# Layer norm behind a pair's copies, masked minima, and seven transposes per unit of scores

## What was changed

Queries get the factor -1/8 through their weights and bias, so the smallest masked score becomes the exponent's bias directly: the row maxima become minima with a mask of +3e38, and the small multiplication behind them goes. ScalarE waits per head instead of per slot. An odd head's keys are taken in swapped blocks of 64, in the scores by a reversed view and in V by a copy of h with swapped blocks that GpSimd makes once per group; a V block is then six products of 256 columns in place of three of 512. The two half-filled 128x128 blocks of a slot's two heads thereby lie side by side and are transposed as one. VectorE copies both halves of that block, ScalarE 384 columns instead of 448. On VectorE the steps of the next group's layer norm (and SiLU) stand behind the second copy of the unit instead of ahead of the first, and the task "tx" goes from unit 1 to unit 2.

```diff
-MASKED = -3.0e38
+MASKED = 3.0e38
...
+PROBS_OFF = ((0, 2 * KEYS[0]), (KEYS[0], 2 * KEYS[0] + KEYS[1]))
...
+        def by_window(a):
+
+            return a.rearrange("p (c k) -> p c k", k=WINDOW)
+
+        def by_half(a):
+
+            return a.rearrange("p (b c k) -> p b c k", c=2, k=WINDOW)
+
+        def swapped(a):
+
+            return by_half(a)[:, :, ::-1, :]
...
-        TASKS = {0: (("v", 0, 2), ("v", 0, 3)), 1: (("v", 0, 4), ("tx", 1, 0)), 2: (("v", 0, 5), None),
+        TASKS = {0: (("v", 0, 2), ("v", 0, 3)), 1: (("v", 0, 4), None), 2: (("v", 0, 5), ("tx", 1, 0)),
...
+            def swap_h(it):
+
+                pool.wait_ge(h_ready, it + 1)
+                pool.sem_inc(pool_passed, 1)
+                for dst, src in ((hs_hi, h_hi), (hs_lo, h_lo)):
+                    last = pool.tensor_scalar(swapped(dst[:, :]), by_half(src[:, :].bitcast(F32)), 1.0, 1.0, ALU.mult,
+                                              ALU.mult)
+                last.then_inc(hs_ready, 1)
...
+                if u == SWAP_AT and not last:
+                    swap_h(it + 1)
...
-            pool.memset(probs[:, :, :, KEYS[0]:SEQ], 0.0).then_inc(zeros_ready, 1)
+            for b in range(2):
+                pool.memset(probs_t[HEAD_DIM:P, b, 0, PT_FROM:P], 0.0)
+                last = pool.memset(probs_t[0:HEAD_DIM, b, 1, PT_FROM:P], 0.0)
+            last.then_inc(zeros_ready, 1)
+            pool.wait_ge(zeros_ready, 1)
+            swap_h(0)
...
-                    pe.wait_ge(h_ready, it + 1)
+                    pe.wait_ge(hs_ready, it + 1)
                     b, at = i % 4, W_V + i // 4 * 512
                     cols = slice(b * P, (b + 1) * P)
-                    split_product(pe, ps[:, :], (h_hi[:, cols], h_lo[:, cols]),
-                                  w_parts(at, 512)).then_inc(v_done, 1)
+                    for odd in range(2):
+                        hi, lo = ((h_hi, h_lo), (hs_hi, hs_lo))[odd]
+                        dst, w, w_low = (m.rearrange("p (n d) -> p n d", d=HEAD_DIM)[:, odd::2, :] for m in (
+                            ps[:, :], w_hi[:, at:at + 512], w_lo[:, at:at + 512]))
+                        last = split_product(pe, dst, (hi[:, cols], lo[:, cols]), (w, w_low))
+                    last.then_inc(v_done, 1)
...
-                            last = pe.matmul(s_ps[b][hd][:, M_OFF[i]:M_OFF[i] + KEYS[i]], q[head, queries],
-                                             k[head, keys], start=n == 0, stop=n == 2)
+                            dst, own = s_ps[b][hd][:, M_OFF[i]:M_OFF[i] + KEYS[i]], k[head, keys]
+                            if hd:
+                                dst, own = by_window(dst), by_window(own)[:, ::-1, :]
+                            last = pe.matmul(dst, q[head, queries], own, start=n == 0, stop=n == 2)
...
+                own = probs[:, s % 4, :]
                 for hd in range(2):
-                    for n, j in enumerate((1, 0)):
-                        for i in (1, 0):
-                            last = pe.transpose(s_ps[b][hd][:, SEQ * n + P * i:SEQ * n + P * (i + 1)],
-                                                probs[:, s % 4, hd, SEQ * i + P * j:SEQ * i + P * (j + 1)],
-                                                ident[:, :])
+                    if hd:
+                        pe.transpose(s_ps[b][1][:, 0:P], own[:, P:2 * P], ident[:, :])
+                    for n, j, i in ((0, 1, 1), (1, 0, 1), (1, 0, 0)):
+                        at = PROBS_OFF[hd][i] + (P * j, (P * (1 - j), WINDOW)[1 - i])[hd]
+                        last = pe.transpose(s_ps[b][hd][:, SEQ * n + P * i:SEQ * n + P * (i + 1)],
+                                            own[:, at:at + P], ident[:, :])
                     last.then_inc(t_done, 1)
...
-                act.wait_ge(neg_ready, g + 1)
                 for hd in heads:
+                    act.wait_ge(min_done, g * 2 + hd + 1)
                     for i in range(2):
                         n = 2 * hd + i
-                        a = probs[:, s % 4, hd, SEQ * i:SEQ * i + KEYS[i]]
-                        last = act.activation(a, a, ACT.Exp, bias=neg_max[:, s % 4, n:n + 1], scale=SCALE,
+                        a = probs[:, s % 4, PROBS_OFF[hd][i]:PROBS_OFF[hd][i] + KEYS[i]]
+                        last = act.activation(a, a, ACT.Exp, bias=row_min[:, s % 4, n:n + 1], scale=-1.0,
                                               accum_out=row_sum[:, s % 4, n:n + 1])
...
-                act.copy(probs_t[:, b, 0, PT_FROM:], s_ps[b][0][:, PT_FROM:]).then_inc(pt_ready[0], 1)
+                act.copy(probs_t[:, b, 0, P:], s_ps[b][0][:, P:]).then_inc(pt_ready[0], 1)
...
+            act.wait_ge(wq_scaled, 1)
...
-                            out=probs[:, s % 4, hd, SEQ * i:SEQ * i + KEYS[i]],
-                            in0=s_ps[s % 2][hd][:, M_OFF[i]:M_OFF[i] + KEYS[i]], in1=mask[:, M_OFF[i]:M_OFF[i] + KEYS[i]], scale=1.0,
-                            scalar=MASKED, op0=ALU.add, op1=ALU.max,
-                            accum_out=row_max[:, s % 4, 2 * hd + i:2 * hd + i + 1])
-                    last.then_inc(max_done, 1)
-                dve.wait_ge(max_done, g * 2 + 2)
-                dve.tensor_scalar(neg_max[:, s % 4, :], row_max[:, s % 4, :], -SCALE, None,
-                                  ALU.mult).then_inc(neg_ready, 1)
+                            out=probs[:, s % 4, PROBS_OFF[hd][i]:PROBS_OFF[hd][i] + KEYS[i]],
+                            in0=s_ps[s % 2][hd][:, M_OFF[i]:M_OFF[i] + KEYS[i]], in1=mask[:, hd, M_OFF[i]:M_OFF[i] + KEYS[i]], scale=1.0,
+                            scalar=MASKED, op0=ALU.add, op1=ALU.min,
+                            accum_out=row_min[:, s % 4, 2 * hd + i:2 * hd + i + 1])
+                    last.then_inc(min_done, 1)
...
-                dve.tensor_copy(probs_t[:, b, 1, PT_FROM:], s_ps[b][1][:, PT_FROM:]).then_inc(pt_ready[1], 1)
+                dve.tensor_copy(probs_t[:, b, 1, P:], s_ps[b][1][:, P:])
+                for hd in range(2):
+                    half = slice(hd * HEAD_DIM, (hd + 1) * HEAD_DIM)
+                    last = dve.tensor_copy(probs_t[half, b, hd, PT_FROM:P], s_ps[b][1][half, PT_FROM:P])
+                last.then_inc(pt_ready[1], 1)
...
+                if not (first and u == 0):
+                    probs_t_out(n * 2 - 2, 0)
+                if not (last and u == PAIRS - 1):
+                    evacuate(("k", *pair_after(it, u)))
+                    evacuate(("q", *pair_after(it, u)))
+                reciprocals(n * 2, 2 * u)
+                if not (first and u == 0):
+                    probs_t_out(n * 2 - 1, 1)
...
                     silu(it + 1)
-                if not (first and u == 0):
-                    probs_t_out(n * 2 - 2, 0)
-                if not (last and u == PAIRS - 1):
-                    evacuate(("k", *pair_after(it, u)))
-                    evacuate(("q", *pair_after(it, u)))
-                reciprocals(n * 2, 2 * u)
-                if not (first and u == 0):
-                    probs_t_out(n * 2 - 1, 1)
...
+            dve.tensor_scalar(bias_q[:, :], bias[:, B_QKV:B_QKV + PAIRS], -SCALE, None, ALU.mult)
...
+            dve.wait_ge(wg_in, 16)
+            dve.tensor_scalar(w_raw[:, W_G:W_G + PAIRS * P], w_raw[:, W_G:W_G + PAIRS * P], -SCALE, None,
+                              ALU.mult).then_inc(wq_scaled, 1)
```

More of the change, by code:

```diff
@@ L78, in preln_block @@
         half_b1 = sb("half_b1", [P, 1])
+        bias_q = sb("bias_q", [P, PAIRS])
         w_hi = sb("w_hi", [P, N_W], F32R)
@@ L83, in preln_block @@
         late_raw = sb("late_raw", [P, N_W - W_O])
-        probs = work[:, 0:8 * 512].rearrange("p (r h c) -> p r h c", r=4, h=2)
+        probs = work[:, 0:8 * 512].rearrange("p (r c) -> p r c", r=4)
         probs_t = work[:, 8 * 512:12 * 512].rearrange("p (r h c) -> p r h c", r=2, h=2)
         ident = sb("ident", [P, P])
-        mask = sb("mask", [P, sum(KEYS)])
+        mask = sb("mask", [P, 2, sum(KEYS)])
         stats = sb("stats", [P, BLOCKS, 6])
@@ L101, in preln_block @@
         h_lo = sb("h_lo", [P, GROUP], F32R)
+        hs_hi = sb("hs_hi", [P, GROUP], F32R)
+        hs_lo = sb("hs_lo", [P, GROUP], F32R)
         q_hi = sb("q_hi", [P, GROUP], F32R)
@@ L111, in preln_block @@
         y = sb("y", [P, GROUP])
-        row_max = sb("row_max", [P, 4, 4])
-        neg_max = sb("neg_max", [P, 4, 4])
+        row_min = sb("row_min", [P, 4, 4])
         row_sum = sb("row_sum", [P, 4, 4])
@@ L133, in preln_block @@
         consts_ready = sem("consts_ready")
+        wq_scaled = sem("wq_scaled")
         zeros_ready = sem("zeros_ready")
@@ L144, in preln_block @@
         m2_done, h_hi_ready, h_ready = sem("m2_done"), sem("h_hi_ready"), sem("h_ready")
+        hs_ready = sem("hs_ready")
         q_done, q_hi_ready, q_ready = sem("q_done"), sem("q_hi_ready"), sem("q_ready")
@@ L148, in preln_block @@
         s_done = sem("s_done")
-        max_done, neg_ready = sem("max_done"), sem("neg_ready")
+        min_done = sem("min_done")
```

(30 more changed lines are left out.)

## What the kernel has to compute

```python
h = silu(ln(x) @ W1.T + b1) @ W2.T + b2
q, k, v = split(h @ Wg.T + bg)                  # 16 heads of 64
dots = einsum('bhid,bhjd->bhij', q, k) / 8
dots = where(j >= i + 64, -inf, dots)
x = x + (softmax(dots) @ v) @ Wo.T + bo
x = x + gelu(ln(x) @ w1 + b1) @ w2 + b2
```

## Baseline

| | us |
|---|---|
| time before, median of 3 runs (1231.76 to 1233.32) | 1232.54 |
| the profiled execution's own time | 1232.24 |
| its span | 1230.5 |
| TensorE matmuls busy | 1188.3 (97%) |
| ScalarE busy | 1019.4 (83%) |
| VectorE busy | 987.4 (80%) |
| GpSimd busy | 806.5 (66%) |
| from 100 to 1070 us (970.00): TensorE busy | 956.79 |

### Its profile

The page is one execution under the profiler, slowest core; times in us unless marked ns, Lnnn a source line. Parts: engine busy times, 40 slices in busy tenths (PEclk is TensorE's granted clock), DMA queues, the critical chain, the costliest instruction groups (busy, mean ns, idle before and its releaser), DMA issues.

```text
span 1230.5 us, 32493 instructions
## 1 busy us (share of the span) xinstructions
PE 1188.3 (97%) x9460; PEld 933.8 (76%) x9460; DVE 987.4 (80%) x3620; ACT 1019.4 (83%) x3030; POOL 806.5 (66%) x1421
## 2 busy tenths in 40 slices
PE   6899999999999999999999999999999999988998
PEld 3787778787777777777877777777878787766776
DVE  5788888888888888888887888787888888866996
ACT  3898888898888888888888888888888888876886
POOL 5576757666666767676666667666767676673553
PEclk9999999999999999999999999999999999999999
DMA  7000000000000000000000000000000000000111
GB/s 226 2 2 2 2 0 0 0 0 0 0 0 0 0 0 0 0 0 0 0 0 0 0 0 0 0 0 0 0 0 0 0 0 1 1 2 9 34 43 52
DMA packets 12352, 11.55 MB, mean 9 GB/s; under 512 B 544, under 2 KB 10016, under 8 KB 12192
## 3 DMA queue, kind: packets, MB, share of 16 engines
q1 hardware_dynamic: 12320, 11.16, 3.0%
HBM read 6.96 MB, written 4.19 MB: 9 GB/s over the span
## 4 chain that ended last, share of the span: by engine, by line
PE 69%; DVE 17%; ACT 7%; issue 4%; POOL 1%; DMA 1%; DVEq 0%; SPq 0%; POOLq 0%; ACTq 0%
PE bank L469 14%; PE bank L457 13%; PE bank L488 13%; PE bank L169 10%; PE bank L171 9%; PE bank L170 9%; DVE work L822 5%; DVE xn L810 5%; ACT work L633 5%; DVE o_lo L792 1%; DVE k_lo L793 1%; ACT work L663 1%; DVE work L871 1%; DVE neg_max L829 1%; ACT k_hi L624 1%
## 5 line engine op out<-in xcount | busy, mean ns | idle before, releaser
L303 POOL TENSOR_SCALAR work<-work,inv_sum 128x192 f32<-128x192 f32 (+1 forms) x1024 | 440.7, 452 | 336.9 <-DVE inv_sum L834 335.3
L633 ACT ACTIVATE work<-work,neg_max 128x192 f32<-128x192 f32 (+1 forms) x1024 | 483.4, 475 | 155.9 <-DVE neg_max L829 155.9
L822 DVE CUSTOM_DVE_ANT_0 work<-bank,mask 128x192 f32<-128x192 f32 (+1 forms) x1024 | 338.1, 385 | 71.9 <-PE bank L457 56.6
L469 PE MATMUL bank<-ident,work 128*128 128x128 f32 x2048 | 272.1, 276 | 1.0 <-DVE row_max L822 1.0
L469 PEld LDWEIGHTS bank<-ident,work 128*128 128x128 f32 x2048 | 228.8, 140 | 53.4 <-issue 34.0
L488 PE MATMUL bank<-work,v 128*64 128x256 f32 (+1 forms) x2048 | 222.0, 358 | 4.0 <-ACT o_f L624 3.4
L633 ACT ACTIVATION_READ_ACCUMULATOR work<-work,neg_max 128x1 f32 x1024 | 195.7, 191 | 0.0
L488 PEld LDWEIGHTS bank<-work,v 128*64 128x64 f32 x2048 | 140.8, 136 | 60.4 <-issue 8.7
L314 POOL TENSOR_TENSOR o_lo<-o_f,o_hi 128x512 fp32r<-128x512 f32 x128 | 165.4, 1292 | 10.7
L457 PE MATMUL bank<-k_hi,q_hi 64*128 64x192 f32 (+1 forms) x1024 | 155.8, 301 | 0.2 <-DVE q_lo L793 0.2
L871 DVE COPY work<-bank 128x448 f32<-128x448 f32 x256 | 154.1, 602 | 0.6 <-PE bank L469 0.6
(11 more groups left out here) (99 smaller groups left out, 2161.9 us busy)
## 6 DMA issues: line engine op xcount, KB each, us to landing
out<-x_all SPq DMA_DIRECT2D x16, 256.0 KB, 2.3
work<-in_wgt SPq DMA_DIRECT2D x1, 1536.0 KB, 6.8
x_all<-in_x SPq DMA_DIRECT2D x2, 256.0 KB, 5.1
late_raw<-in_wot SPq DMA_DIRECT2D x1, 512.0 KB, 7.8
late_raw<-in_fw SPq DMA_DIRECT2D x2, 256.0 KB, 8.0
work<-in_w1t SPq DMA_DIRECT2D x1, 64.0 KB, 2.6
work<-in_w2t SPq DMA_DIRECT2D x1, 64.0 KB, 3.0
bias<-in_biases SPq DMA_DIRECT2D x1, 16.0 KB, 2.7
```

Of the source, the lines that this page charges most:

```text
L303: last = pool.tensor_scalar(a, a, inv_sum[:, s % 4, 2 * hd + i:2 * hd + i + 1], 1.0, ALU.mult, ALU.mult)
L469: last = pe.transpose(s_ps[b][hd][:, SEQ * n + P * i:SEQ * n + P * (i + 1)], probs[:, s % 4, hd, SEQ * i + P * j:SEQ * i + P * (j + 1)], i ...
L633: last = act.activation(a, a, ACT.Exp, bias=neg_max[:, s % 4, n:n + 1], scale=SCALE, accum_out=row_sum[:, s % 4, n:n + 1])
L822: last = dve.tensor_tensor_reduce(out=probs[:, s % 4, hd, SEQ * i:SEQ * i + KEYS[i]], in0=s_ps[s % 2][hd][:, M_OFF[i]:M_OFF[i] + KEYS[i]], ...
```

## Expected

TensorE was taken to bound the attention part; 1232.5 - 28 (transposes) - 16 (gap) + 2 (V) + 3 (start) = 1193.5 us, with a little given back to new waits 1195 us, 8 in 10 between 1184 and 1209 us.

## Measured

Faster: a run takes 3.2% less time than it did.

The changed kernel took 1193.24 us, median of 4 runs (1192.54 to 1193.48), against 1232.93 us for the kernel before beside it: a ratio of 0.9676, 95% interval 0.9659 to 0.9693, 39.7 us less. A second set on another occasion gave 0.9662 (0.9646 to 0.9678). The kernel before took from 1232.9 to 1236.2 us on the different occasions, so what follows compares ratios, or traces with traces.

A forecast was written before the change was run, and what follows sets the result against it.

The forecast's parts named there:

- Two transposes fewer per unit: Attention units on TensorE: two of sixteen transposes removed, 0.109 us each, 0.22 us a unit, 28 us less over 128 units.
- the assumption that each unit is bounded by TensorE's list to its end: Attention part: units follow almost without a gap, 7.91 us each, so whatever shortens TensorE's list comes off the end.
- The gap in unit 1: Unit 1 loses about 1.07 us against 7.91 us; closing this gap saves about 16 us over 15 groups.
- The reason for that gap: Unit 1's V block waits for the keys' low part, which VectorE makes only behind the layer norm.
- The minima, forecast as VectorE's own gain: VectorE loses the small multiplication and exponentials start per head; counts only where TensorE waits, no size in the sum.
- VectorE's extra copies fit into idle time: VectorE's extra copies, like GpSimd's swap, should fit into idle time; nothing added to the sum.
- V in six products: V block: six products of 256 columns take 0.71 us against 0.70 to 0.72 us for three; up to 2 us over 128 blocks.
- the other side that the forecast named: Strided V products no faster than 512-column ones, 0.23 us each: 89 us more, about 1282 us; slower given 0.07.
- The start: Kernel start: scaling query weights ahead of ScalarE's first copy and the first swap cost an estimated 3 us.

## Afterwards

### Why the prediction was right, and where two of its terms were not

The forecast was 1195 us; 1193.24 us was measured. The main cause of the gain has two halves, told apart by putting one transpose per slot back into the changed kernel, so that TensorE again does sixteen in a unit (one pair of heads for two sequences): TensorE's shorter list gave 17 to 19 us by the timed runs (20.3 us in the trace), shorter waits of TensorE, most of all for VectorE, gave the rest, 22.5 us in the trace. The whole gain hangs on the small multiplication being gone from VectorE's loop; with it added back, its result unused, the kernel took 1235.24 us, as long as before; about half of that loss is VectorE's added time, the other half a pause at the start of each pass of its loop from the second on.

- **Two transposes fewer per unit, forecast 28 us.** Mis-sized: 17 to 19 us by the timed runs. In most units the size is right, 0.20 to 0.22 us. In unit 1 nothing is gained, since TensorE there waits 0.21 us for GpSimd, which starts 0.27 us later with the moved norm than without it, and in unit 5, which ends in a wait for VectorE, 0.13 us. The step that failed is the assumption that each unit is bounded by TensorE's list to its end.
- **The gap in unit 1, where TensorE's V block waited for VectorE's low part of the keys, forecast 16 us.** Right in size: at eight transposes unit 1 went from 9.41 to 7.92 us, of which 0.44 us is the task "tx" moved to unit 2, so 1.05 us against 1.07 us forecast. Small waits in units 0 and 3 went too (0.19 and 0.12 us), which the forecast had not read; with those and the first and last group the waits gave 22.5 us.
- **The reason for that gap, that VectorE makes the low part of the keys only behind the norm.** True but half of it. The kernel before with the norm moved alone gained 17.4 us; with the minima alone, norm in its old place, it gained 21 us, because VectorE, rid of two multiplications (0.79 us), reached the keys 0.8 us sooner. Each closes most of the gap, together they give 1.4 us per group and not 2.2 us. In the changed kernel the norm's move is worth 9 to 11 us.
- **The minima, forecast as VectorE's own gain, without a term in the sum.** This step failed. With the maxima and their multiplication alone put back the changed kernel took 1244.48 us, 50 to 52 us more. The shared transposes hang on the minima: alone, with norm and maxima as before, they made the kernel 47 us slower (1281.35 us). The copies of the half blocks, 0.45 us per slot, delay the low part of the keys, and a group takes 68.5 us in the loop's first pass against 67.3 us before. In the later passes it takes 70.5 us, with a pause of VectorE at the loop's start: the two added VectorE instructions per slot were no longer paid for by two removed ones, and the longer loop was fetched anew in every pass.
- **VectorE's extra copies fit into idle time.** Held, but only in company: the two of a slot take 0.45 us, about what the multiplication that went had taken (0.39 us on average). The multiplication on the page before, and the copies on the page of the changed kernel:

```profile
L829 DVE TENSOR_SCALAR neg_max<-row_max 128x4 f32<-128x4 f32 x256 | 101.0, 394 | 8.9
```

```profile
L919 DVE COPY work<-bank 64x64 f32<-64x64 f32 x512 | 110.9, 217 | 3.5
```

- **V in six products, forecast up to 2 us.** Right: a V block has 0.70 us in the changed kernel, and with eight transposes the plain units 4 and 6 last 7.92 us, as before. Products start 0.12 us apart in the timeline, so the strided columns did not slow them, and the other side that the forecast named, products of half width no faster than those of full width and 1282 us, was not seen:

```profile
26.59 0.28 PE L176 MATMUL bank<-w_hi,h_hi 128*128 128x256 f32 x1
...
26.71 0.28 PE L177 MATMUL bank<-w_lo,h_hi 128*128 128x256 f32 x1
...
26.83 0.28 PE L178 MATMUL bank<-w_hi,h_lo 128*128 128x256 f32 x1
```

- **The start, estimated at 3 us.** The first scores came 2.2 us later, but that time scatters: they start at 25.9 to 27.4 us in the four traces of kernels that do not scale the query weights and at 27.4 to 28.7 us in the seven that do, 1.3 us later on average.

The sum was good because one term was too large by about 8 us (28 against 20.3 us in the trace) and another too small by about 6 us (16 against 22.5 us). That the two errors nearly cancelled was luck.

### What to carry to other kernels

Parts of a change that close the same gap don't add up, and a part that looks like a side gain may be what pays for the others: run each alone and each put back before saying what gave the time. When an engine runs a long unrolled loop, count the instructions that an edit adds to the body, not only their time, and look at the packets of the instruction queue: here two more per slot cost as much as all that the change had won, about half of it through the fetching. A shorter list on the engine that bounds a stretch is worth its full length only in the units where nothing else comes last; read that unit by unit.

### What the hardware showed unexpectedly

- VectorE's loop, two instructions per slot longer (32 per pass: 338 instruction records in the trace instead of 306), was fetched in every pass from the second on: 83 or 84 instruction packets instead of 18, and a pause of 3.06 to 3.40 us at the loop's start, in all four kernels that have those instructions beside the shared transposes' copies. Moving the loop by 90 instructions did not change it. The Trainium skill, in "Runtime: NRT & Kernel Launch", section "Instruction fetch mechanics", says that an engine holds only a small stretch of its program and that a taken branch to a target outside it forces a fetch by DMA before execution goes on. The trace agrees: the pause is at the jump back, packets move in every pass, and the first pass has no pause. Why 306 records stay and 338 do not, the runs do not show.
- The four steps of the norm on VectorE took 2.08 us before, 2.38 us with the minima alone and 2.58 us with the norm put back, for the same work; one step alone took from 0.33 to 1.47 us. In the kernel before the long one of unit 1 (1.31 us) fell beside GpSimd's splitting of the values (508.42 to 509.75 us). Behind the copies the steps' mean in the loop was 0.42 us, against 0.58 us before. Whether GpSimd causes this was not tried.
